# Two changes in one program: a token-MLP stage unrolled, with row tiles and centred weights, and other places for the attention's statistics

## What was changed

In the small networks the loop is gone: all four groups are written out in one block with one order for each engine, and each group has its own tile X. The products with W1 take the 32 rows of one image alone, from the rows where they lie, into four banks. The weights of the second layer, its bias and the diagonal for the residual are centred over the channels ahead, so that layer norms 2 and 4 have no mean to take; ScalarE takes the first and the last of the squares; and bo_time is loaded by itself ahead of the weights. In the attention, "res", "rs", "vr", "out", "ors" and the transposes "vT" get other places in WORK.

```diff
-            at = (img - 1) * PER + (6, 16, 26, 38, 52, 66, 80)[f]
+            at = (img - 1) * PER + (4, 12, 20, 28, 38, 48, 58)[f]
...
-        vr = (img - 2) * PER + 82 if img > 1 else (img - 1) * PER + 1 if img else -LEAD - 20
+        vr = (img - 2) * PER + 62 if img > 1 else (img - 1) * PER + 1 if img else -LEAD - 20
...
-        timed += [(vr - 8, ("res", img)), (vr - 4, ("rs", img)), (vr, ("vr", img)), (v, ("v", img))]
-        out = score_at(img, NJ) + LAG + 14
-        timed += [(out, ("out", img)), (out + 4, ("ors", img))]
+        timed += [(vr - 19, ("res", img)), (vr - 7, ("rs", img)), (vr, ("vr", img)), (v, ("v", img))]
+        out = (img + 1) * PER + 28
+        timed += [(out, ("out", img)), (out + 14, ("ors", img))]
...
                 def squares(x, t, mean, centred):
+                    if STAT[x]:
+                        pool.wait_ge(var_ready, STAT[x])
...
+    STEPS = [(q, i, f) for i in range(2) for q in range(NQ) for f in range(NF)]
+    LNS = [("centre", 0, 1), ("scale", 0, 1)]
+    LNS += [("centre", q, 1) for q in range(1, NQ)]
+    for q in range(1, NQ):
+        LNS.insert(LNS.index(("centre", q, 1)) + (2 if q + 1 < NQ else 1), ("scale", q, 1))
+    for q in range(NQ):
+        LNS += [("scale", q, 2)] + ([("scale", q - 1, 3)] if q else []) + [("centre", q, 3)]
+    LNS += [("scale", NQ - 1, 3)] + [("scale", q, 4) for q in range(NQ)]
...
-        W1Z = [[sb(f"w1{n}{b}", [P, HID]) for b in range(QD)] for n in "ab"]
-        TR = [pb(f"tr{i}", [P, QB]) for i in range(RT_RING)]
-        H = [pb(f"h{i}", [P, QB]) for i in range(RH)]
+        TR = pb("tr", [P, QB])
+        H = [pb(f"h{b}", [P, QB]) for b in range(QD)]
...
+                        wstep(nc.vector.tensor_scalar(DG[i][:], J[:], GC[i][:], None, ALU.mult))
+                        wstep(nc.vector.tensor_reduce(WM[i][:], W2[i][:], AX.X, ALU.add))
+                        wstep(nc.vector.tensor_scalar(WM[i][:], WM[i][:], 1.0 / C, None, ALU.mult))
+                        wstep(nc.vector.tensor_scalar(W2[i][:], W2[i][:], WM[i][:], None, ALU.subtract))
...
-                            nc.tensor.matmul(H[(n0 + n) % RH][:, 0:hi - lo], W1Z[i][b][:],
-                                             XT[s][:, lo:hi], start=True, stop=True).then_inc(h_full, 1)
+                        nc.tensor.matmul(H[b][:, 0:hi - lo], W1[i][r, :], XT[g % RX][r, 0:hi - lo],
+                                         start=True, stop=True).then_inc(h_full, 1)
...
+                for g in range(NG + 3):
+                    if g < NG:
+                        hidden(g)
+                    if g + 1 < NG:
+                        flip(g + 1)
+                    if 0 <= g - 3 < NG:
+                        flip_back(g - 3)
+                    if 0 <= g - 1 < NG:
+                        second(g - 1)
```

More of the change, by code:

```diff
@@ L618, in token_mlps @@
     NQ = m.NB // QD
-    PAIR = 2 if NQ % 2 == 0 else 1
     QB, TB = 512, 4
@@ L622, in token_mlps @@
     W = NT * QD
+    WIDE = [P, W, C]
     def rows(t):
@@ L628, in span @@
         return QB * f, min(QB * (f + 1), S)
+    STEPS = [(q, i, f) for i in range(2) for q in range(NQ) for f in range(NF)]
+    NG = len(STEPS)
+    LNS = [("centre", 0, 1), ("scale", 0, 1)]
[5 more added lines that the diff above has]
+    LNS += [("scale", NQ - 1, 3)] + [("scale", q, 4) for q in range(NQ)]
+    CENTRED = {x[1:]: n for n, x in enumerate(y for y in LNS if y[0] == "centre")}
+    SCALED = {x[1:]: n for n, x in enumerate(y for y in LNS if y[0] == "scale")}
+    FIRST, FINAL = (0, 1), (NQ - 1, 4)
+    SQUARED = {x: n for n, x in enumerate(y for y in SCALED if y not in (FIRST, FINAL))}
     with ExitStack() as ctx:
@@ L638, in sem @@
             return ctx.enter_context(nc.semaphore(f"{tag}_{name}"))
-        X = [sb(f"x{s}", [P, NT, QD, C]) for s in range(PAIR)]
-        SQ = [sb(f"sq{s}", [P, NT, QD, C]) for s in range(PAIR)]
-        XT = [sb(f"xT{s}", [P, S]) for s in range(PAIR)]
+        X = [sb(f"x{q}", [P, NT, QD, C]) for q in range(NQ)]
+        SQ = [sb(f"sq{i}", [P, NT, QD, C]) for i in range(2)]
         MEAN, VAR, RT, TM = [sb(n, [P, W]) for n in ("mean", "var", "rt", "tm")]
[L644 to L647, removed]
+        RX, RU, RZ = 3, 2, 2
+        XT = [sb(f"xT{i}", [P, QB]) for i in range(RX)]
+        HS = [sb(f"hs{i}", [P, QB]) for i in range(2 * QD)]
+        Z = [sb(f"z{i}", [P, QB]) for i in range(RZ)]
         W1 = [sb(f"w1{n}", [P, HID]) for n in "ab"]
-        W1Z = [[sb(f"w1{n}{b}", [P, HID]) for b in range(QD)] for n in "ab"]
         W2 = [sb(f"w2{n}", [HID, C]) for n in "ab"]
+        WM = [sb(f"wm{n}", [HID, 1]) for n in "ab"]
         B1 = [sb(f"b1{n}", [HID, 1]) for n in "ab"]
@@ L658, in token_mlps, with results, images @@
         B2 = [sb(f"b2{n}", [P, 1]) for n in "ab"]
+        J = sb("j", [P, P])
         ROW = {n: sb(f"row_{n}", [P, C]) for n in ("bo_time", "g2", "be2", "bo_recv", "g4", "be4")}
-        TR = [pb(f"tr{i}", [P, QB]) for i in range(RT_RING)]
-        H = [pb(f"h{i}", [P, QB]) for i in range(RH)]
+        TR = pb("tr", [P, QB])
+        H = [pb(f"h{b}", [P, QB]) for b in range(QD)]
         U = [pb(f"u{i}", [P, QB]) for i in range(RU)]
         OB = pb("ob", [P, QB])
-        LOADS = 2 * (4 * QD + 3) + len(ROW)
-        w_in, w_mm, w_step = sem("w_in"), sem("w_mm"), sem("w_step")
+        LOADS = 2 * (4 * QD + 3) + len(ROW) - 1
+        time_in, w_in, w_mm, w_step, w_ready = [sem(n) for n in ("time_in", "w_in", "w_mm", "w_step", "w_ready")]
+        added, centred, scaled = sem("added"), sem("centred"), sem("scaled")
+        squared, squared_act, sq_read, vec = sem("squared"), sem("squared_act"), sem("sq_read"), sem("vec")
+        affine, grown, stored = sem("affine"), sem("grown"), sem("stored")
+        tr_full, tr_read = sem("tr_full"), sem("tr_read")
+        h_full, gelu_done = sem("h_full"), sem("gelu_done")
+        u_full, z_done = sem("u_full"), sem("z_done")
+        ob_full, x_done = sem("ob_full"), sem("x_done")
+        def results(q, i):
+            return (i * NQ + q + 1) * NF
+        def images(q):
+            return m.T[:, q * QD:(q + 1) * QD].rearrange("p b t c -> p t b c")
         with nc.Block() as block:
@@ L669, in _ @@
             def _(sp):
+                sp.dma_start(ROW["bo_time"][:], w["bo_time"][None, :].to_broadcast([P, C])).then_inc(time_in, 16)
                 n = 0
@@ L682, in _, with square, row @@
                 for name, t in ROW.items():
-                    sp.dma_start(t[:], w[name][None, :].to_broadcast([P, C])).then_inc(w_in, 16)
-                    n += 1
+                    if name != "bo_time":
+                        sp.dma_start(t[:], w[name][None, :].to_broadcast([P, C])).then_inc(w_in, 16)
+                        n += 1
                 assert n == LOADS
+            @block.gpsimd
+            def _(pool):
+                def square(q, which):
+                    if which in (1, 3):
+                        pool.wait_ge(centred, CENTRED[q, which] + 1)
+                    else:
+                        pool.wait_ge(x_done, results(q, which // 2 - 1))
+                    n = SCALED[q, which]
+                    if n >= 2:
+                        pool.wait_ge(sq_read, n - 1)
+                    nc.gpsimd.tensor_tensor(SQ[n % 2][:], X[q][:], X[q][:], ALU.mult).then_inc(squared, 1)
+                def row(name, n=NT, r=P):
+                    return ROW[name][0:r, None, None, :].to_broadcast([r, n, QD, C])
+                pool.wait_ge(time_in, 16)
+                for q in range(NQ):
+                    nc.gpsimd.tensor_tensor(X[q][:], images(q), row("bo_time"), ALU.add).then_inc(added, 1)
+                    if q >= 2:
+                        square(q - 1, 1)
+                square(NQ - 1, 1)
+                pool.wait_ge(w_ready, 2)
+                for q in range(NQ):
+                    square(q, 2)
+                    if q:
+                        square(q - 1, 3)
+                    pool.wait_ge(scaled, SCALED[q, 2] + 1)
+                    nc.gpsimd.tensor_tensor(X[q][:], X[q][:], row("g2"), ALU.mult).then_inc(grown, 1)
+                    pool.wait_ge(grown, q + 1)
+                    nc.gpsimd.tensor_tensor(X[q][:], X[q][:], row("be2"), ALU.add).then_inc(affine, 1)
+                square(NQ - 1, 3)
+                for q in range(NQ - 1):
+                    square(q, 4)
+                    pool.wait_ge(scaled, SCALED[q, 4] + 1)
+                    nc.gpsimd.tensor_tensor(X[q][:], X[q][:], row("g4"), ALU.mult).then_inc(grown, 1)
+                    pool.wait_ge(grown, NQ + q + 1)
+                    nc.gpsimd.tensor_tensor(images(q)[:, 0:NT - 1], X[q][:, 0:NT - 1], row("be4", NT - 1),
+                                            ALU.add).then_inc(stored, 1)
+                    nc.gpsimd.tensor_tensor(images(q)[0:LAST, NT - 1:], X[q][0:LAST, NT - 1:], row("be4", 1, LAST),
+                                            ALU.add).then_inc(stored, 1)
+                pool.wait_ge(stored, 2 * NQ - 2)
```

(168 more changed lines are left out.)

164 lines of the change are left out of this document (removed).

## What the kernel has to compute

```python
# the small networks (L1), on every token; _ln is over the 32 channels
dim_in  = _ln(time_in + bo_time, g1, be1)
dim_in  = _ln(dim_in + _mlp(dim_in, W1a, b1a, W2a, b2a), g2, be2)      # 32 -> 128 -> 32, exact gelu
dim_enc = _ln(dim_in + bo_recv, g3, be3)
dim_enc = _ln(dim_enc + _mlp(dim_enc, W1b, b1b, W2b, b2b), g4, be4)
# the causal attention (L2, and L3 alike), 3136 tokens an image, one head of 32 channels
t = t + softmax(causal(Q K^T / sqrt(32))) V        # Q, K, V from _ln_t(t)
t = t + expert_layer(_ln_t(t))
```

## The kernel as it stood

| what | value |
|---|---|
| median of three runs | 5601.22 us (5593.69 to 5619.05) |
| profiled execution: its own time / its span | 5603.53 / 5601.8 us |
| busy: TensorE, VectorE, ScalarE, GpSimd | 84%, 57%, 51%, 27% of the span |
| granted TensorE clock, 40 slices of 140 us | 0.9 or 1.0 in the attention, between 0.6 and 0.9 in slices 10 to 14, where the small networks run |
| TensorE from 2325 to 2725 us, in L2's attention | 388.98 of 400 us busy, granted clock 0.95 |
| score products of L2 (L392), 32 rows by 128 columns of weights, 512 columns, 3488 of them | 777.4 us busy, 513 ns each |
| small steps of a layer norm in the small networks, 128x100 (L600 to L603, L597, L598, L807) | 12 + 3 a norm, 211 to 262 ns each |

### Its profile

How to read it: one execution, slowest core, us unless ns; L and a number is a source line. 1 busy time by engine, 2 the same in 40 slices (tenths; PEclk the granted TensorE clock), 3 DMA queues, 4 the chain that set the end, 5 groups by cost and what they waited for, 6 DMA issues and landing times. The chain is left out here.

```text
span 5601.8 us, 103204 instructions
## 1 busy us (share of the span) xinstructions
PE 4716.7 (84%) x38998; PEld 2859.7 (51%) x38998; DVE 3201.9 (57%) x6585; ACT 2851.2 (51%) x5789; POOL 1495.0 (27%) x2262
## 2 busy tenths in 40 slices
PE   4888888884747499999999999669999999999964
PEld 2666666662313255555555555455555555555544
DVE  5777777774544355565555556236555555565622
ACT  3666766662424255555555555225555555555521
POOL 3111111101343423333323232012233332333200
PEclk9999998897879689999999999669999999999966
DMA  1100000000000000000000000000000000000002
GB/s 27 22 2 2 2 2 2 2 2 3 1 1 0 0 1 2 2 2 2 2 2 1 2 2 2 5 0 2 2 2 1 2 2 2 2 2 2 2 4 46
DMA packets 348178, 22.43 MB, mean 4 GB/s; under 512 B 346388, under 2 KB 347700, under 8 KB 347700
## 3 DMA queue, kind: packets, MB, share of 16 engines
q1 hardware_dynamic: 347700, 16.03, 3.9%
HBM read 7.88 MB, written 6.42 MB: 3 GB/s over the span
## 5 line engine op out<-in xcount | busy, mean ns | idle before, releaser
L549 DVE TENSOR_REDUCE L3a_mx<-L3a_r 128x1 f32<-128x512 f32 (+4 forms) x1344 | 773.6, 628 | 425.3 <-PE L3a_r L413 418.3
L549 DVE TENSOR_REDUCE L2a_mx<-L2a_r 128x1 f32<-128x512 f32 (+4 forms) x1344 | 772.9, 627 | 419.7 <-PE L2a_r L413 412.5
L413 PE MATMUL L3a_r<-L3a_vT,L3a_qT 32*128 32x512 f32 (+3 forms) x3488 | 919.7, 538 | 30.0 <-ACT L3a_e L512 17.3
L413 PE MATMUL L2a_r<-L2a_vT,L2a_qT 32*128 32x512 f32 (+3 forms) x3488 | 912.0, 533 | 27.4 <-ACT L2a_e L512 14.7
L392 PE MATMUL L3a_r<-L3a_qT,L3a_vT 32*128 32x512 f32 (+4 forms) x3488 | 785.0, 518 | 15.4 <-ACT L3a_e L512 11.2
L392 PE MATMUL L2a_r<-L2a_qT,L2a_vT 32*128 32x512 f32 (+4 forms) x3488 | 777.4, 513 | 15.6 <-ACT L2a_e L512 11.2
L512 ACT ACTIVATE L3a_e<-L3a_r 128x512 f32<-128x512 f32 (+3 forms) x1344 | 668.2, 569 | 192.0 <-PE L3a_r L392 187.4
L512 ACT ACTIVATE L2a_e<-L2a_r 128x512 f32<-128x512 f32 (+3 forms) x1344 | 667.1, 569 | 185.6 <-PE L2a_r L392 181.4
L413 PEld LDWEIGHTS L3a_r<-L3a_vT,L3a_qT 32*128 32x128 f32 x3488 | 404.1, 192 | 189.4 <-DVE L3a_mx L549 97.2
L413 PEld LDWEIGHTS L2a_r<-L2a_vT,L2a_qT 32*128 32x128 f32 x3488 | 398.8, 190 | 186.9 <-DVE L2a_mx L549 97.2
L1438 POOL TENSOR_SCALAR win_xw<-win_xr,win_rs,win_sh 32x343 f32<-32x343 f32 (+7 forms) x432 | 186.0, 445 | 946.9 <-DVE win_sh L1307 946.8
(11 more groups left out here) (359 smaller groups left out, 7600.8 us busy)
## 6 DMA issues: line engine op xcount, KB each, us to landing
L2a_qT<-L2a_nm SPq DMA_DIRECT2D x768, 0.5 KB, 2.0
L3a_qT<-L3a_nm SPq DMA_DIRECT2D x768, 0.5 KB, 2.0
T<-in_x SPq DMA_DIRECT2D x16, 384.0 KB, 3.8
out<-T SPq DMA_DIRECT2D x16, 384.0 KB, 4.0
win_mq<-win_nmt SPq DMA_DIRECT2D x256, 3.1 KB, 1.7
win_msk<-in_L_conv_pos_emb SPq DMA_DIRECT2D x49, 0.2 KB
L2a_qT<-L2a_nm SPq DMA_DIRECT2D x32, 0.2 KB, 1.8
L3a_qT<-L3a_nm SPq DMA_DIRECT2D x32, 0.2 KB, 1.8
```

Of the source, the lines that this page charges most:

```text
L413: return nc.tensor.matmul(bank_of(x)[:, o:o + c1 - c0], QT_[g0:g0 + C, img % 2, q0:q0 + P], VT[g0:g0 + C, img % 2, c0:c1], start=start, st ...
L549: return nc.vector.tensor_reduce(to, frm, AX.X, ALU.max)
```

## On the chip

Change in run time: -7.1%.

The changed kernel takes 5210.43 us (5203.04 to 5221.77), against 5610.14 us for the kernel before beside it: a ratio of 0.9291, interval 0.9258 to 0.9325.

A forecast was written before the change was run, and what follows sets the result against it. The prediction saw no full engine in the small networks' stage, and TensorE 97% busy in each attention. From 5601 us it took 300 for the stage and 20 for the attentions: 5281, predicted as 5280 us, between 5190 and 5380.

The forecast's parts named there:

- the stage of the small networks: Small networks: from some 634 us to 330 us, 300 us less, by overlap without the loop's barrier.
- the two attentions: L2 and L3: later roots return perhaps 10 us a layer, 20 us in all.
- banks in reserve: L2 attention: they cover most of ScalarE's 129 us of waits for the variances.
- TensorE at 97%: In each attention TensorE is 97% busy; only perhaps 10 us a layer was forecast there.
- the two sums for the stage after: Small networks: eight networks need some 230 us, VectorE's norms about 250 us, and both overlap.
- 45 us ahead of the first network and 35 us of waits and tail: Small networks: time added to the overlapped work, putting the stage at 330 us.
- The steps: Small networks: four W1 products take about 1.5 us; ScalarE becomes the slower side, about 4.5 us a step of 512 columns.
- The way to slower: Attentions: masks and additions queue behind GpSimd's res and vr; TensorE loses 350 us, time 5631 us; slower given chance 0.03.

The follow-up runs named there:

- the old distances but the new places: Changed kernel with res 8 and rs 4 ahead of vr, out 20 behind the image, ors 4 behind out; vT and vr stay at new places: 5209.22 us.

## Review

### Why the prediction was right in its sum, and wrong in its terms

The forecast was 5280 us, 5190 to 5380, and the kernel took 5210.43 us. That the sum fell within its range is luck: 300 us were forecast from the stage of the small networks and 20 us from the two attentions, and 214.4 us and 176.0 us came, so that two errors of opposite sign met. The gain has two main causes. In the attentions, ScalarE no longer waits for a variance where TensorE has only small blocks of work left, which gave most of the 176.0 us. In the stage, the order without the loop gave 147.0 us and the centred weights 65.7.

- **The attentions, 20 us forecast.** The step that failed: "banks in reserve cover most of that; later roots return perhaps 10 us a layer". With the attention's whole old order put back into the changed kernel the time was 5389.36 us, and the attentions were as long as before (1659.5 and 1667.9 us, where they take 1575.4 and 1577.4 with the new order): the order alone made the gain. The main cause is ScalarE's wait for the coming image's variance where it fell on the image's last block, whose scores have 64 columns. In the old order ScalarE stood 3.75 us there, TensorE then 1.47 us, its granted clock fell partly to the lower level of 1.2 GHz (1.00 before, 0.75 of full speed on average over the next 5 us), and 24 products took 4.08 us that take 2.78 us in the changed kernel. Over L2 TensorE lost 28.7 us in standstill and 55.4 us in slower products. With the sums for the coming image's variance taken eleven units earlier and their root three, all else of the old order kept, 64 and 75 us of the 84 and 90 came back (by the medians of the whole time 131.8 of 178.9 us). The wait in itself isn't the cost: with the old distances but the new places, ScalarE still waited 115.5 us in L2 and nothing was lost, though its waits for a coming image were also shorter there (2.52 us in the one shown). Either half of the new order was nearly enough. That the small banks make the reserve thin at that place is read from the trace; no run changed the number of banks, and none put back the old places of the transposes without that of "vr".
- **TensorE at 97% taken for a limit.** The forecast took it for little room. In 800 us of L2 from 2114 us on, TensorE was busy 773.68 us with the whole old order, and 790.60 us with only the old distances, at mean clocks of 0.96 and 1.00: busy time counted the slow stretches as work.
- **The stage, 300 us forecast.** The forecast took the stage before for 634 us, with 43 us ahead of the first add; the first load was issued only 33.1 us ahead of it, and the stage took 624.4 us. Of the two sums for the stage after, 230 us for the networks' steps and 250 us on VectorE, VectorE's sets it: taking means in norms 2 and 4 again lengthened the stage by 65.0 us. VectorE's own work was well sized, 320.5 - 81.9 = 238.6 us where about 250 was forecast. The step that failed is that its instructions were taken to run beside GpSimd's at their lone times. Missing were the 81.9 us in which they were held by GpSimd's (means above the lone ones, times counts: 13.3 us in the subtractions, 26.8, 24.4 and 10.6 in the first three small steps, 6.7 in the products that make the mean). VectorE stood idle for the other 89.5 us of the 410.0, where the forecast had 45 us ahead of the first network and 35 us of waits and tail. With GpSimd's passes for the rows g2, be2, g4 and be4 cut to one tile of 25 the stage took 327.8 us: 43.8 us of held steps and 38.4 us of VectorE's waits were gone. That this is close to the forecast 330 us is no proof of the forecast, for that kernel leaves work out.
- **The steps.** 1.5 us were forecast for a step's four products with W1, and they took 1.4 us on average (38.9 us for 28 steps); 4.5 us were forecast for a step of 512 columns, and the steps start about 4.1 us apart. But products over all 128 rows cost the stage only 1.7 us: TensorE had been waiting for VectorE. It was then busy 306 of 313 us, so under a shorter VectorE chain the row tiles are likely worth more; no run tested that. The centred weights gave 65.7 us. The other 147.0 us are the rest of the new stage: the order in which groups overlap past the loop's old turns, bo_time ahead (the first product with W1 starts 48.1 us after the first load, where it started after 69.2), and the squares and rows moved to other engines; their shares are not shown.
- **The way to slower.** The fear was 350 us from GpSimd's earlier places delaying masks and additions; the attentions became 85.3 and 90.7 us shorter.

### What to carry to other kernels

Look for where a wait falls, not only how long it is: here a wait of 4.55 us at one place cost TensorE 0.79 us at full clock, and one of 3.75 us at an image's small blocks cost it 1.47 us and a slower clock behind. Before work is overlapped between VectorE and GpSimd, count the VectorE instructions that a GpSimd pass holds; here they added 81.9 us to a stage of 410.0. A TensorE that is 97% busy may still run below its full clock, so read the granted clock beside the busy share.

### What the runs showed of the hardware

A VectorE step on one tensor with constants, or an operation on two tensors in SBUF, stood until the GpSimd pass under way had ended: a subtraction of 3.49 us took 10.14 us, and small steps of 0.21 us up to 6.99 us, while reductions stayed at 3.49 us. With GpSimd's passes back to back, three small steps took three passes. The Trainium skill, SBUF — State Buffer, section Who interferes with whom, says that GpSimd's only ports are one of VectorE's two pairs, held under an exclusive lock for a whole instruction, that a VectorE instruction with two SBUF inputs can clash there, and one on a tensor and constants too when it runs in a two-port mode, but not a reduction. The trace agrees, by the numbers just given; which mode a step ran in is not seen there.

Four products on 32 rows each took 1.14 us together in the fastest steps, where four over all 128 rows, put back into the changed kernel, took 3.70 us. The Trainium skill, TensorEngine Tiling (Array Packing), section Theoretical Speedup, gives up to four times for 32 rows. Here 3.70 / 1.14 is 3.2 times.

The row tiles came with a lower clock: in the body of the stage the mean granted clock was 0.85 with TensorE busy 230 of 311 us, and 0.98 with the products over all 128 rows, where TensorE was busy 306 of 313 us.
